# Six weight pieces ahead of the second network, activations rounded with sign, and a piece's limits on VectorE

### What does this kernel compute?

```python
def _quant_elem(x, mbits):          # 2 exponent bits, mbits mantissa bits
    emin, max_norm = 0.0, (2.0 - 2.0 ** (-mbits)) * 2.0 ** EMAX
    e = jnp.floor(jnp.log2(jnp.maximum(jnp.abs(x), 2.0 ** (-30))))
    step = jnp.exp2(jnp.maximum(e, emin) - mbits)
    return jnp.clip(jnp.round(x / step) * step, -max_norm, max_norm)
def _mx_quant(x, mbits):            # one shared exponent for each block of 32
    xb = x.reshape(s[:-1] + (s[-1] // BLOCK, BLOCK))
    amax = jnp.max(jnp.abs(xb), axis=-1, keepdims=True)
    scale = jnp.exp2(jnp.floor(jnp.log2(jnp.where(amax > 0, amax, 1.0))) - EMAX)
    return (_quant_elem(xb / scale, mbits) * scale).reshape(s)
def _mx_linear(x, w):
    return jnp.matmul(_mx_quant(x, 3), _mx_quant(w, 1).T)
gate = _mx_linear(x, w_gate)
up = _mx_linear(x, w_up)
inter = jax.nn.silu(gate) * up
return _mx_linear(inter, w_down)
```

### What was edited?

Three things change. (1) A piece's three limits are one product on VectorE with a constant tile of three factors, in place of three on GpSimd, and VectorE's order of a piece becomes maximum, limits, clip of the piece before, magic number, clip below of the piece before, addition. (2) Activations of the last network are rounded with their sign, as the weights are: no separate magnitude and sign, and a clip from below in place of the multiplication by the sign. (3) VectorE does 5 pieces by the end of the first level, 6 ahead of the second network and leaves 5 for the last attention; loads, magnitudes, transposes and stores move along, the first magnitudes wait for the comparisons (`s_side`) instead of the folds (`s_used`), and fillers are cut.

```diff
@@ Rounding
-    def split(self, act, src, size):
-        self.nc.scalar.activation(self.magic, src, ACT.Abs, scale=2.0 ** (23 - self.MBITS)).then_inc(self.s_split, 1)
-        self.nc.scalar.activation(size, src, ACT.Abs).then_inc(self.s_split, 1)
-        self.nc.scalar.activation(self.sign, src, ACT.Sign).then_inc(self.s_split, 1)
+    def magnitudes(self, act, src):
+        self.nc.scalar.activation(self.magic, src, ACT.Abs, scale=2.0 ** (23 - self.MBITS)).then_inc(self.s_magnitudes, 1)
...
-        nc.vector.tensor_scalar(self.mlow, self.am, 0.25 * 1.5 * 2.0 ** (23 - self.MBITS), None, ALU.mult)\
-            .then_inc(self.s_step, 1)
-        nc.vector.tensor_scalar(self.lim, self.am, self.LARGEST, None, ALU.mult).then_inc(self.s_step, 1)
+        dve.wait_ge(self.s_factors, 6)
+        nc.vector.tensor_tensor(self.limits, self.am.rearrange("p (a g) -> p a g", a=1).broadcast_to([P, 3, self.nb]),
+                                self.factors[:, :].rearrange("p (i a) -> p i a", a=1).broadcast_to([P, 3, self.nb]),
+                                ALU.mult).then_inc(self.s_step, 1)
...
-        self.nc.vector.tensor_tensor(size, self.magic, size, ALU.subtract).then_inc(self.s_step, 1)
+        self.nc.vector.tensor_tensor(size, self.magic, src, ALU.add).then_inc(self.s_step, 1)
...
-        self.nc.vector.tensor_tensor(out, out, self.sign, ALU.mult).then_inc(self.s_step, 1)
+        self.nc.vector.tensor_tensor(by_element(out), by_element(out), per_element(self.nlim), ALU.max).then_inc(self.s_step, 1)
@@ MxWeights
-    def block_limits(self, pool, p):
+    def block_limits(self, dve, p):
...
-        nc.gpsimd.tensor_scalar(mlow, am, 0.25 * 1.5 * 2.0 ** 22, None, ALU.mult).then_inc(self.s_sub, 1)
-        nc.gpsimd.tensor_scalar(lim, am, 1.5, None, ALU.mult).then_inc(self.s_sub, 1)
-        nc.gpsimd.tensor_scalar(nlim, am, -1.5, None, ALU.mult).then_inc(self.s_sub, 1)
+        dve.wait_ge(self.s_factors, 6)
+        dve.wait_ge(self.s_sc, 5 * p + 2)
+        nc.vector.tensor_tensor(self.limits[p % 2][0:r, :, 0:nb], am, factors, ALU.mult).then_inc(self.s_sc, 1)
...
             self.block_maxima(dve, p)
+            self.block_limits(dve, p)
             if p:
                 self.clipped(dve, p - 1)
+            self.magic_number(dve, p)
+            if p:
                 self.clipped_below(dve, p - 1)
-            self.magic_number(dve, p)
             self.magic_added(dve, p)
...
         for p in pieces:
-            self.block_limits(pool, p)
             self.rounded(pool, p)
@@ build_program
-N2, N3, N4, N5, N6 = 3, 3, 8, 24, 26
+N2, N3, N4, N5, N6 = 5, 6, 11, 27, 29
@@ sync
-                sp.wait_ge(nf4.s_used, LEVELS * CHUNKS)
+                sp.wait_ge(nf4.s_side, LEVELS * CHUNKS)
                 for p in range(3, MX_RING):
                     mxw.loaded(sp, p)
                 sp.wait_ge(nf4.s_w3t, MT)
                 a2.key_value_loads(sp)
-                for p in range(MX_RING, 9):
+                for p in range(MX_RING, 12):
...
@@ tensor
-                mxw.transposes(pe, range(0, 2))
-                kept_busy(chip, pe, 0, 50)
+                mxw.transposes(pe, range(0, 4))
+                kept_busy(chip, pe, 0, 8)
 
                 a1.outputs(pe)
+                mxw.transposes(pe, range(4, 5))
...
-                kept_busy(chip, pe, 0, 30)
+                kept_busy(chip, pe, 0, 10)
...
-                kept_busy(chip, pe, 4, 16)
...
-                kept_busy(chip, pe, 4, 16)
...
-                mxw.transposes(pe, range(22, 23))
-                kept_busy(chip, pe, 6, 60)
+                mxw.transposes(pe, range(25, 26))
+                kept_busy(chip, pe, 6, 40)
...
-                mxw.transposes(pe, range(29, 32))
+                mxw.transposes(pe, range(32, MxWeights.PIECES))
                 kept_busy(chip, pe, 6, 50)
                 a3.output(pe)
-                mxw.transposes(pe, range(32, MxWeights.PIECES))
 
                 kept_busy(chip, pe, 5, 120)
@@ scalar
+                act.wait_ge(nf4.s_side, LEVELS * CHUNKS)
+                mxw.magnitudes(act, range(0, 2))
                 nf4.silus(act, nf4.tiles_of(CHUNKS - 2))
-                act.wait_ge(nf4.s_used, LEVELS * CHUNKS)
-                mxw.magnitudes(act, range(0, 3))
+                mxw.magnitudes(act, range(2, 4))
                 for n in nf4.tiles_of(CHUNKS - 1):
                     nf4.stored(act, n)
                 nf4.silus(act, nf4.tiles_of(CHUNKS - 1))
-                mxw.magnitudes(act, range(3, 4))
-                mxw.stores(act, range(0, 2))
-                mxw.magnitudes(act, range(4, 5))
+                mxw.magnitudes(act, range(4, 7))
+                mxw.stores(act, range(0, 3))
+                mxw.magnitudes(act, range(7, 8))
...
@@ vector
                 mxw.steps(dve, range(0, 1))
                 nf4.dequantized_last(dve)
+                mxw.steps(dve, range(1, 2))
                 nf4.products(dve, nf4.tiles_of(CHUNKS - 2))
-                mxw.steps(dve, range(1, N2))
+                mxw.steps(dve, range(2, N2))
                 nf4.products(dve, nf4.tiles_of(CHUNKS - 1))
                 nf4.updated(dve)
 
                 ln_statistics(chip, dve, 2)
                 ln_normalized(chip, dve, 2, 3)
+                mxw.steps(dve, range(N2, N3))
                 a1.updated(dve)
...
                 a3.maxima_spread(dve)
-                mxw.steps(dve, range(N6 + 3, N6 + 7))
+                mxw.steps(dve, range(N6 + 3, MxWeights.PIECES))
                 a3.divided(dve)
-                mxw.steps(dve, range(N6 + 7, MxWeights.PIECES))
                 mxw.clipped(dve, MxWeights.PIECES - 1)
                 mxw.clipped_below(dve, MxWeights.PIECES - 1)
                 a3.updated(dve)
```

More of the change, by code:

```diff
@@ L1099, with __init__ @@
     LARGEST = 2.0 - 2.0 ** -MBITS
[L1101 to L1104, removed]
-        self.s_step = chip.sem(name + "_round_step")
-        self.s_split, self.before = split, before
-    def split(self, act, src, size):
-        self.nc.scalar.activation(self.magic, src, ACT.Abs, scale=2.0 ** (23 - self.MBITS)).then_inc(self.s_split, 1)
-        self.nc.scalar.activation(size, src, ACT.Abs).then_inc(self.s_split, 1)
-        self.nc.scalar.activation(self.sign, src, ACT.Sign).then_inc(self.s_split, 1)
+    FACTORS = (0.25 * 1.5 * 2.0 ** (23 - MBITS), LARGEST, -LARGEST)
+    def __init__(self, chip, name, take, c, magnitudes, before, factors, ready):
+        self.chip, self.nc = chip, chip.nc
+        self.nb = nb = c // MXB
+        self.am = take(nb, F32)
+        self.limits = take(3 * nb, BF16).rearrange("p (i g) -> p i g", i=3)
+        self.mlow, self.lim, self.nlim = (self.limits[:, k, :] for k in range(3))
+        self.magic = take(c, BF16)
+        self.s_step = chip.sem(name + "_round_step")
+        self.s_magnitudes, self.before = magnitudes, before
+        self.factors, self.s_factors = factors, ready
+    def magnitudes(self, act, src):
+        self.nc.scalar.activation(self.magic, src, ACT.Abs, scale=2.0 ** (23 - self.MBITS)).then_inc(self.s_magnitudes, 1)
     def block_limits(self, dve, src):
@@ L1162, in __init__ @@
         self.am = [gap.take(nb) for _ in range(2)]
-        self.mlow = [gap.take(nb, BF16) for _ in range(2)]
-        self.lim = [gap.take(nb, BF16) for _ in range(2)]
-        self.nlim = [gap.take(nb, BF16) for _ in range(2)]
+        self.limits = [gap.take(3 * nb, BF16).rearrange("p (i g) -> p i g", i=3) for _ in range(2)]
+        self.mlow, self.lim, self.nlim = ([limits[:, i, :] for limits in self.limits] for i in range(3))
+        self.factors = chip.sb("mxw_factors", [P, 3])
+        self.activation_factors = chip.sb("f3_factors", [P, 3])
         self.magic = [take(D, BF16) for _ in range(MAGIC_RING)]
@@ L1179, in __init__, with constants @@
         self.s_w = sem("mxw_stored")
+    def constants(self, pool):
+        for i, factor in enumerate((0.25 * 1.5 * 2.0 ** 22, 1.5, -1.5)):
+            self.chip.nc.gpsimd.memset(self.factors[:, i:i + 1], factor).then_inc(self.s_factors, 1)
+        for i, factor in enumerate(Rounding.FACTORS):
+            self.chip.nc.gpsimd.memset(self.activation_factors[:, i:i + 1], factor).then_inc(self.s_factors, 1)
     def piece(self, p):
@@ L1941, in __init__ @@
         self.ht = t(MT * P, BF16).rearrange("p (m t) -> p m t", m=MT)
-        self.s_split = sem("f3_split")
-        self.round_x = Rounding(chip, "f3_x", t, D, self.s_split, 0)
-        self.rounding = [Rounding(chip, f"f3_hidden_{n}", t, c, self.s_split, 3 * n + 3) for n, (_, c) in enumerate(self.PARTS)]
+        self.s_mag = sem("f3_magnitudes_ready")
+        common = (weights.activation_factors, weights.s_factors)
+        self.round_x = Rounding(chip, "f3_x", t, D, self.s_mag, 0, *common)
+        self.rounding = [Rounding(chip, f"f3_hidden_{n}", t, c, self.s_mag, n + 1, *common)
+                         for n, (_, c) in enumerate(self.PARTS)]
         self.s_gu = sem("f3_gate_or_up_ready")
@@ L1976, in down @@
```

(63 more changed lines are left out.)

144 lines of the change are left out of this document (70 added, 74 removed).

### What does the profiler show before the change?

One profiled execution on the slowest core, in us unless ns is written; L12 is line 12 of the kernel. 1 busy time (PEld: TensorE's weight loads), 2 busy tenths in 40 slices (PEclk: granted clock), 3 DMA queues, 4 the chain that ended last, 5 costly groups with the idle time before them and its releaser, 6 DMA issues.

```text
span 402.8 us, 7306 instructions; the slowest of 8 cores (395.1 to 402.8 us)
## 1 busy us (share of the span) xinstructions
PE 352.4 (87%) x2654; PEld 224.2 (56%) x2656; DVE 343.8 (85%) x585; ACT 228.4 (57%) x702; POOL 93.3 (23%) x177
## 2 busy tenths in 40 slices
PE   3759897979889899999989989997999988887976
PEld 3523453534546565665655875997434747634844
DVE  4689998999999879998947589999988888998583
ACT  4255678497999998998622421433473222171361
POOL 3410000010000000000014146664553734263020
PEclk9665999998999999999998999999999999999877
DMA  5530591202112021002024736557330210600000
GB/s 122 183 107 0 151 307 34 81 0 78 27 54 81 0 80 56 10 2 79 2 115 148 264 116 237 174 213 236 127 119 2 85 36 2 150 20 0 2 2 26
DMA packets 15813, 35.49 MB, mean 88 GB/s; under 512 B 3105, under 2 KB 5025, under 8 KB 14882
## 3 DMA queue, kind: packets, MB, share of 16 engines
q1 hardware_dynamic: 15634, 31.89, 24.6%
q10 hardware_dynamic: 144, 3.15, 2.1%
HBM read 33.65 MB, written 0.26 MB: 84 GB/s over the span
## 4 chain that ended last, share of the span: by engine, by line
PE 48%; DVE 19%; ACT 15%; issue 8%; DMA 4%; POOL 4%; SPq 1%; ACTq 0%; DVEq 0%; POOLq 0%
PE bank L356 17%; ACT region_nf L397 6%; PE bank L446 4%; ACT region_nf L308 4%; PE bank L212 4%; DVE region_scratch L1219 3%; DVE region_nf L344 3%; PE bank L497 3%; PE bank L1483 3%; DMA region_scratch<-in_mask 2%; PE bank L1458 2%; PE bank L421 2%; PE bank L1475 2%; DMA region_nf<-in_l_w_up 2%; PE bank L1421 2%
## 5 line engine op out<-in xcount | busy, mean ns | idle before, releaser
L344 DVE TENSOR_SCALAR region_nf<-region_nf 128x1536 f16<-128x1536 f32 x157 | 138.8, 953 | 5.7 <-ACT region_nf L308 4.0
L356 PE MATMUL bank<-region_nf 128*128 128x512 f16 x495 | 126.8, 397 | 9.1 <-ACT region_nf L397 6.6
L356 PEld LDWEIGHTS bank<-region_nf 128*128 128x128 f16 x495 | 47.3, 101 | 64.4 <-issue 12.0
L308 ACT ACTIVATE region_nf<-region_nf,nf_rec 128x64 f32<-128x64 f32 x240 | 60.9, 405 | 7.5 <-DVE nf_rec L295 7.5
L212 PE MATMUL bank<-zeros 128*128 128x128 bf16 x797 | 56.8, 231 | 2.1 <-POOL nf_shift L263 2.1
L212 PEld LDWEIGHTS bank<-zeros 128*128 128x128 bf16 x797 | 52.0, 105 | 7.2 <-issue 3.0
L397 ACT ACTIVATE region_nf<-bank,nf_absmax_scaled 128x64 f32<-128x64 f32 x238 | 49.7, 396 | 10.8 <-PE bank L356 8.0
L1232 POOL TENSOR_SCALAR region_scratch<-region_scratch 128x16 bf16<-128x16 f32 (+2 forms) x34 | 13.2, 387 | 162.4 <-DVE region_scratch L1222 160.7
L1258 POOL TENSOR_TENSOR region_nf<-region_nf 128x512 bf16<-128x512 f32 (+2 forms) x34 | 38.8, 1142 | 28.1 <-DVE region_nf L1250 28.1
L1219 DVE TENSOR_REDUCE region_scratch<-region_nf 128x16 f32<-128x512 f32 (+2 forms) x34 | 33.6, 989 | 0.1
L1323 ACT COPY region_nf<-bank 128x512 bf16<-128x512 bf16 (+1 forms) x22 | 12.5, 570 | 27.6 <-PE bank L1312 27.6
(11 more groups left out here) (279 smaller groups left out, 524.7 us busy)
## 6 DMA issues: line engine op xcount, KB each, us to landing
region_nf<-in_l_w SPq DMA_DIRECT2D x30, 256.0 KB, 3.4
region_nf<-in_l_wq ACTq DMA_DIRECT2D x1, 3072.0 KB, 11.8
region_nf<-in_l_wo SPq DMA_DIRECT2D x4, 768.0 KB, 4.9
region_nf<-in_l_w_gate SPq DMA_DIRECT2D x10, 256.0 KB, 3.5
region_nf<-in_l_w_up SPq DMA_DIRECT2D x10, 256.0 KB, 3.8
region_nf<-in_l_w_down SPq DMA_DIRECT2D x8, 256.0 KB, 2.9
region_l<-in_l_worg SPq DMA_DIRECT2D x1, 1024.0 KB, 9.2
region_l<-in_l_down SPq DMA_DIRECT2D x1, 1024.0 KB, 11.2
```

What stands on the lines that cost most here:

```text
L308: op = self.chip.nc.scalar.activation(self.blocks(c)[:, g, :], self.blocks(c)[:, g, :], ACT.Copy, scale=self.rec[:, c % 2, g:g + 1])
L344: self.chip.nc.vector.tensor_scalar(side, self.raw[c % RAW_RING], BOUNDS[i], step, ALU.is_le if i < ZERO else ALU.is_gt, ALU.mult).then_in ...
L356: mm = self.chip.nc.tensor.matmul(self.chip.bank(5 + j), self.fold[:, i, :], self.sides[at % SIDE_RING][:, j * D:(j + 1) * D], start=(i == ...
```

### How long did it take before?

| | |
|---|---|
| time, median of 3 runs | 405.73 us (402.45 to 420.66) |
| profiled execution | 404.87 us; span of its slowest core 402.8 us |
| cores' spans | 395.1 to 402.8 us |
| busy share of the span | PE 87%, DVE 85%, ACT 57%, POOL 23% |
| chain that ended last, by engine | PE 48%, DVE 19%, ACT 15%, issue 8%, DMA 4%, POOL 4% |
| granted clock of TensorE in the slowest core | 0.945 |

### What was expected?

VectorE's remaining weight pieces were taken to set the time from 231 us to the third level's attention end. Sum: 405.7 - 5 - 1 - 1.1 - 0.5 + 1.5, about 399.5 us, range 394.5 to 405.0.

### What happened to the run time?

Change in run time: +1.6%.

The changed kernel takes 411.86 us (median of 10 runs) against 405.25 us for the kernel before (median of 10). Some executions of either kernel are some per cent longer, with a lower granted clock on one half of the chip (one of the ten here, 437.35 us); ratios and intervals leave these out. The ratio is 1.0162, 95% interval 1.0132 to 1.0191. The profiled execution took 412.11 us.

A forecast was written before the change was run, and what follows sets the result against it.

The forecast's parts named there:

- Where pieces stand sets the time, since VectorE is busy nearly without a break: From 231 us to the third level's attention end, the number of pieces VectorE must still round sets the time, 3.2 us each.
- a gain of 1 us: Last attention: the piece behind the division leaves; its transposes held up 120 filler matmuls ending 1 us after VectorE's rounded activations.
- Two pieces less in front of the division: 5 us off: Last attention: two pieces instead of four between maxima and division; exponentials and weighted values become the limit, 5 us less.
- The three pieces come back at the start for 1.5 us: Start: two pieces mostly into VectorE's 5.7 us idle hole, one into the second attention's waits; plus 1.5 us.
- The strongest way to slower: Start: extra pieces wait for loads and rounding, full 9.6 us on the path, TensorE's clock falls; near 409 us, slower 0.08.
- the ring of buffers: Start: extra early pieces wait for loads and rounding in a ring of four buffers, putting their full 9.6 us on the path.
- The limits on VectorE cost nothing, give or take 1.5 us: Per piece, VectorE's added small product (0.17 to 0.3 us) against reordering worth some 0.2 us: zero, give or take 1.5 overall.
- Twenty fillers less ahead of the third network: 1.1 us: Ahead of the third level's network, cutting 60 fillers to 40 takes 1.1 of their 3.35 us.
- Merged limits in the last network: 0.5 us: Last network: merging the limits saves 0.5 us.

### Why was the prediction wrong?

The prediction was 399.5 us (394.5 to 405.0), 1.5% faster; the changed kernel takes 411.86 us, 1.6% slower (1.0132 to 1.0191).

**Main cause.** Each engine runs its list in order, and the change put weight pieces in front of work on the path, in TensorE's list above all. In the last attention the last piece's transposes, moved ahead of the output product, wait for a clip that VectorE does only behind the division; 50 fillers and the product stand behind them. VectorE waited 8.79 us for that product. With these transposes alone put behind the product the kernel took 406.13 us, 5.7 us less, and the last attention 37.08 us instead of 42.24. At the start, the stretch up to the first network's update and the second attention grew by 2.5 and 3.4 us. TensorE idled 4.05 us there and went on at half its clock; with 66 fillers in that gap and 40 behind it they grew by 0.8 and 1.7 us only. With the transposes behind the product, such fillers, and the old order of transposes and stores around the second attention, VectorE's pieces placed as changed, the kernel took 403.37 us.

Step by step:

- *Where pieces stand sets the time, since VectorE is busy nearly without a break.* The runs confirm the first half of this: with the old places and the new rounding the kernel took 404.53 us, no change that shows. But the place that counted most was one on TensorE. The prediction counted VectorE's work and read the move of the last piece's transposes as a gain of 1 us, because 120 fillers behind them ended 1 us after VectorE's rounded activations. This is the step that failed: the move cost 5.2 us. The 1 us was a reading of the slowest core alone, too: there and on one other core the fillers took 8.05 us; on the other six they took 6.86 us and ended just ahead of the activations.
- *Two pieces less in front of the division: 5 us off.* Mis-sized. From the first maximum to the division it went from 12.31 to 9.50 us, 2.8 us shorter and not 5, because VectorE then waits 3.06 us for TensorE's weighted values. The bound could be read beforehand: in the kernel before, those products ended at 361.25 us and the division started at 363.62, so about 2.4 us was to be had from VectorE's side alone.
- *The three pieces come back at the start for 1.5 us.* They cost 5.9 us (2.5 and 3.4). VectorE's hole of 5.74 us was filled as said. What was missed is that the holes of one engine are the cover of another: while VectorE rounded extra pieces, TensorE had nothing to do from 215.0 to 219.1 us, its granted clock fell to 0.50 (the level of 1.2 GHz), and the three product groups of the second attention took 1.87, 2.06 and 1.06 us instead of 1.06, 1.11 and 0.66. With 66 fillers in that hole and 40 behind it the first network ended 1.7 us earlier and the second attention took 9.7 us instead of 11.3, so 3.4 of the 5.9 us came back with the clock. The other 2.5 stayed when the order of transposes and stores was put back as well; there VectorE is mostly what is waited for. TensorE's last products of the first network still wait for it (0.38 us), and in the second attention the sixth piece delays the reciprocal by 0.6 us and the copy behind it takes 0.8 us longer than before. On the Trainium skill's page "TensorE: Matmul & The Clock Gate", Part 1: The HAM clock gate (the "warmup" mystery), an array that idles is gated to half its clock, and activity releases it; the 0.50 behind the idle stretch agrees, and so does the 0.93 from 235 to 240 us, behind 6 us in which TensorE was busy for 5.86.
- ScalarE's list was lengthened as well, in the second attention. Its timeline in the changed kernel; the norm was ready at 226.06:

```profile
226.03 0.59 ACT L1334 COPY region_nf<-bank 128x512 bf16<-128x512 bf16 x1 [0.77 <-PE bank L1323]
...
226.51 0.63 ACT L1221 ACTIVATE region_nf<-region_nf 128x512 bf16<-128x512 f32 x1
227.16 1.28 ACT L931 ACT_TABLE_LOAD   x1
228.45 0.63 ACT L931 ACTIVATE region_scratch<-h_norm 128x512 f32<-128x512 f32 x1
```

  A store, a magnitude and then the table load stand in front of the exponential, which starts 2.4 us behind the norm. In the kernel before the table was loaded while the norm was still being made, and the exponential started 0.6 us behind it (224.50 against 223.89). A run with the old order of transposes and stores there shortened the stretch from 11.3 to 9.4 us, but on most cores its own 50 fillers, at the low clock, then stood in the way. With the clock repaired first, the old order gained nothing more (9.66 against 9.68 us), since VectorE's sixth piece was next to be waited for. What the queue costs by itself in the changed kernel was not isolated.
- *The strongest way to slower: the early pieces on the path, and fewer fillers with a falling clock, near 409 us.* The clock was the right mechanism at the start. The guess that loads and the ring of buffers would be what delays was wrong: up to 238 us no instruction of a piece shows a wait in VectorE's timeline.
- *The limits on VectorE cost nothing, give or take 1.5 us.* Right. The product takes 0.21 us, and two pieces take 6.26 us with it against 6.23 before. With the old schedule and the new rounding the kernel took 404.53 us, ratio 0.9966 (0.9919 to 1.0014).
- *Twenty fillers less ahead of the third network: 1.1 us.* Mis-sized: 0.42 us in that stretch. In the kernel before the norm ended at 322.36 us and the transposes behind the fillers began at 323.02, so at most 0.66 us could be had.
- *Merged limits in the last network: 0.5 us.* Not seen: 25.80 us before, 25.81 changed. The two limits that were merged took 0.21 us from the start of the first to the start of what followed (376.50 to 376.71), the merged one takes 0.24 (384.66 to 384.90).

What the placing is worth without its side effects: with all of these put right, as in the run of 403.37 us, the last attention is 3.1 us shorter than in the kernel before, but the first network's end, the second attention and the second network are 0.8, 1.7 and 0.7 us longer, and the whole is 0.3% below the kernel before (0.9944 to 0.9998). Moving work of the bounding engine forward gained little because its holes there were not free. Why the second network is longer stays open.

### What carries over to other kernels?

Before work is moved into another engine's hole, follow every engine that takes part in it: a piece that VectorE does early also stands in TensorE's and ScalarE's lists, and what stands behind it there waits for its last operand. For each instruction moved ahead of one on the path, ask when its own input is ready, and put fillers where they run under a known wait, not behind one. And when one engine's share in front of a join is cut, read from the trace when the other engines reach that join: the gain ends there.

### What did the hardware show?

- Fillers behind a wait cost more than ahead of it: 50 took 4.91 us at a granted clock of 0.57 in the changed kernel, where TensorE came from 4.54 us of waiting, and 2.96 us at 1.00 in the kernel before. Leaving them out shortened the last attention by 2.5 us only, since the product behind them then took 5.74 us at 0.64 instead of 3.65 at 1.00.
- The granted clock stayed at 0.50 from 219 to 235 us although TensorE was busy for 5.86 of the last 6.0 us.
- VectorE's copy with a broadcast in the second attention took 1.22 us where GpSimd's subtraction ran beside it (228.21 to 229.36 us, in the run of 403.37 us), and 0.43 us in the kernel before, where GpSimd was idle. One program shows both: with only the order around the second attention put back, three cores, where the copy started 0.22 us behind the subtraction's start, took 1.21 us, and the other five, where the subtraction had ended or had 0.11 us left, took 0.43. The Trainium skill's page "Advanced Engine Details and Errata", Mode Summary, says that VectorE's second port is shared with GpSimd, and that instructions of GpSimd and those of VectorE that use both ports block each other; the copy's end 0.29 us behind the subtraction's agrees with that, but whether this copy uses both ports no run here shows.
